# A graph attention layer: the turning product of a finished block's score sums, in three parts in three steps

**Trace summary.** How to read it: one execution, slowest core, us unless ns; L and a number is a source line. 1 busy time by engine, 2 the same in 40 slices (tenths; PEclk the granted TensorE clock), 3 DMA queues, 4 the chain that set the end, 5 groups by cost and what they waited for, 6 DMA issues and landing times.

```text
span 2183.5 us, 39805 instructions
## 1 busy us (share of the span) xinstructions
PE 1787.8 (82%) x10834; PEld 1544.6 (71%) x10834; DVE 1748.6 (80%) x3730; ACT 807.1 (37%) x1872; POOL 1624.1 (74%) x1700
## 2 busy tenths in 40 slices
PE   8878778878888878888888887878888888887786
PEld 7767667667667767767767776766776777776675
DVE  5598878878788787887878878878788787887877
ACT  2443333433333333343333333334334333333416
POOL 7677777777777777777777777777777777777745
PEclk9986767877777776786777777777678677777868
DMA  9876666656666666665665666666666566666654
GB/s 360 276 225 216 204 194 201 218 178 209 215 195 206 195 207 207 202 208 189 209 215 186 202 209 203 199 211 204 197 200 216 180 209 214 194 207 196 218 196 118
DMA packets 191039, 452.42 MB, mean 207 GB/s; under 512 B 91470, under 2 KB 99102, under 8 KB 176928
## 3 DMA queue, kind: packets, MB, share of 16 engines
q0 software_dynamic: 79088, 215.20, 33.0%
q1 hardware_dynamic: 111792, 235.81, 32.0%
HBM read 420.87 MB, written 29.98 MB: 206 GB/s over the span
## 4 chain that ended last, share of the span: by engine, by line
PE 40%; DVE 37%; issue 14%; DVEq 6%; POOL 2%; DMA 1%; ACT 1%; SPq 0%; POOLq 0%; ACTq 0%
PE agg_ps L834 11%; PE aux_ps L846 8%; DVE kq L1144 8%; DVE ssum L1147 8%; PE eh_ps L826 7%; DVE kq L1138 5%; DVE ring L998 5%; PE agg_ps L836 4%; DVEq L1077 4%; PE qe_ps L816 3%; DVE z_live L1097 2%; PE aux_ps L730 2%; DVE z_live L1101 2%; DVE z_live L1088 2%; POOL ring L550 2%
## 5 line engine op out<-in xcount | busy, mean ns | idle before, releaser
L550 POOL DMA_INDIRECT ring<-kv_rows,src_t x1621 | 1542.6, 952 | 503.5 <-issue 480.2
L826 PE MATMUL eh_ps<-we_sb,ea 128*128 128x128 f32 x3328 | 623.5, 347 | 175.4 <-DVE kq L1144 170.0
L826 PEld LDWEIGHTS eh_ps<-we_sb,ea 128*128 128x128 f32 x3328 | 552.6, 251 | 193.9 <-DVE kq L1144 105.8
L834 PE MATMUL agg_ps<-onehot,ring 128*128 128x42 f32 x3328 | 536.7, 322 | 185.3 <-DVE ring L998 184.3
L834 PEld LDWEIGHTS agg_ps<-onehot,ring 128*128 128x128 f32 x3328 | 523.2, 239 | 225.0 <-issue 199.5
L628 ACT ACTIVATE qe_ps<-sclip 128x32 f32<-128x32 f32 x416 | 83.6, 201 | 1268.2 <-DVE sclip L1149 1259.3
L1138 DVE TENSOR_TENSOR kq<-ring,qe_ps 128x512 f32<-128x512 f32 x416 | 279.9, 673 | 239.7 <-PE qe_ps L816 169.4
L1144 DVE TENSOR_TENSOR kq<-kq,eh_ps 128x512 f32<-128x512 f32 x416 | 286.4, 689 | 53.8 <-PE eh_ps L826 10.4
L623 ACT ACTIVATE ohT<-ohT,ones 126x512 bf16<-126x512 bf16 x416 | 300.2, 722 | 13.5
L1147 DVE TENSOR_REDUCE ssum<-kq 128x32 f32<-128x512 f32 x416 | 285.4, 686 | 14.2
L621 ACT ACTIVATE ohT<-rel_wide,minus_w 126x512 bf16<-126x512 bf16 x416 | 294.9, 709 | 0.0
(11 more groups left out here) (146 smaller groups left out, 1034.4 us busy)
## 6 DMA issues: line engine op xcount, KB each, us to landing
ea<-in_edgeT SPq DMA_DIRECT2D x104, 1024.0 KB
rel_wide<-rel_rows SPq DMA_DIRECT2D x104, 512.0 KB, 4.6
ring<-kv_rows,src_t POOLq DMA_INDIRECT x1621
q_win<-q_rows SPq DMA_DIRECT2D x416, 31.5 KB
kv_rows<-ring SPq DMA_DIRECT2D x24, 512.0 KB, 11.7
q_rows<-q_st SPq DMA_DIRECT2D x27, 360.0 KB
ring<-in_xT SPq DMA_DIRECT2D x12, 512.0 KB, 8.1
xq<-in_xT SPq DMA_DIRECT2D x25, 240.0 KB, 3.6
```

The source lines that it names most:

```text
L550: pool.indirect_dma_start(out=kv[:, s, j, :], out_offset=None, in_=kv_rows, in_offset=bass.IndirectOffsetOnAxis(ap=src_t[:, n * TILES + j: ...
L826: last = pe.matmul(eh_ps[s % 2][:, j * P:(j + 1) * P], ea[:, s % EARS, j * P:(j + 1) * P], we_sb[:, :], start=True, stop=True)
L834: pe.matmul(msg_ps[s % 2], kv[:, room_of(s), j, D:KV], onehot[:, s % 8, j, :], start=(j == 0), stop=(j == TILES - 1))
```

**Starting point.**

- time, median of 3 runs: 2185.55 us (2184.82 to 2187.03)
- the profiled execution's own time: 2185.36 us
- its span: 2183.5 us
- PE (TensorE matmul) busy: 1787.8 us, 82%
- DVE (VectorE) busy: 1748.6 us, 80%
- POOL (GpSimd) busy: 1624.1 us, 74%
- ACT (ScalarE) busy: 807.1 us, 37%
- granted TensorE clock, mean: 0.753 of full

**Computes.**

```python
Q, K, V = x @ WQ, x @ WK, x @ WV           # (N, 8, 16)
Eh = edge_attr @ WE                        # (E, 8, 16)
score = exp(clip((K[src] * Q[dst] / sqrt(16) * Eh).sum(-1), -5, 5))
wV = segment_sum(V[src] * score, dst)      # by target node
Z = segment_sum(score, dst)                # (N, 8)
h = x + (wV / (Z + 1e-6)).reshape(N, 128)
h = batch_norm(h) * gamma + beta
out = layer_norm(x + h)
```

**Patch.** The 16 products of `turn_z` are made in three calls: the first quarter of the nodes (4 products) at step 7, the second at step 8, the third and fourth at step 9. The waits stand before the first quarter and the semaphore behind the last. What follows in the turn stands later: the shift by epsilon at step 11 (was 9), the reciprocal at 11 (was 10), the spread at 12 (was 11), the turn back at 13 (was 12), the multiplication into `acc` at 15 (was 14), and the move of the live sums behind step 12 (was 9). The code of the last turn's block behind the loop makes all four quarters at once, as before.

```diff
+Z_STEPS = {7: (0,), 8: (1,), 9: (2, 3)}
-SHIFT = 8
+SHIFT = 11
...
                     if turn != 0:
-                        if u == 9:
+                        if u == 11:
                             z_shift(t, QP)
-                        if u == 11:
+                        if u == 12:
                             z_spread(t, QP)
...
-            def turn_z(t, added, parts):
-                pe.wait_ge(fin_z, 16 * t)
-                pe.wait_ge(agg_added, added)
-                for j in range(TILES):
+            def turn_z(t, added, parts, quarters):
+                if quarters[0] == 0:
+                    pe.wait_ge(fin_z, 16 * t)
+                    pe.wait_ge(agg_added, added)
+                for j in quarters:
                     to = zT_ps[0:parts, j * HEADS:(j + 1) * HEADS]
                     for c in range(TILES):
...
-                last.then_inc(z_turned, 1)
+                if quarters[-1] == TILES - 1:
+                    last.then_inc(z_turned, 1)
...
-                        if u == 7:
-                            turn_z(t, t * SLOTS + LAG, QP)
-                        if u == 12:
+                        if u in Z_STEPS:
+                            turn_z(t, t * SLOTS + LAG, QP, Z_STEPS[u])
+                        if u == 13:
                             turn_back(t, QP)
...
-            turn_z(TURNS, NG, LASTB // TILES)
+            turn_z(TURNS, NG, LASTB // TILES, range(TILES))
...
                     if u == SHIFT + 1:
                         move_z(t)
                     if turn != 0:
-                        if u == 10:
+                        if u == 11:
                             z_reciprocal(t, QP)
-                        if u == 14:
+                        if u == 15:
                             attend(t, t * BLK - BLK, BLK)
```

**After the run.** The edit cost 2.2% of the run time.

The kernel became slower: 2233.8 us (2220.66 to 2242.24, 9 runs) against 2185.95 us (2181.76 to 2188.37, 10 runs), a ratio of 1.0219 with a 95% interval of 1.0196 to 1.0243. The profiled execution of the kernel after has a span of 2226.8 us, 43.3 more than before; its mean granted TensorE clock is 0.692 of full (before: 0.753).

A forecast was written before the change was run, and what follows sets the result against it. The prediction took TensorE to hold VectorE up where the change acts. From 2185.5 us it took 100 us of q product waits and 10 us behind the later move: 2075 us, range 2035 to 2145.

The forecast's parts named there:

- 5.02 us of waiting per turn: VectorE idle for a gathered q product behind the whole burst in TensorE's order; 5.02 x 25 = 126 us, 100 us counted as gained.
- The idea of the split itself: Quarters of about 1.05 us fill TensorE's idle time in a step, so the q product is made a step ahead.
- the forecast sum: Gains over the kernel: 100 us from the q product wait and 10 us behind the later move, off 2185.5 us.
- The two single quarters: First two calls, about 1.05 us each at full clock against 1.8 at half; should cost VectorE nothing.
- the double one: Third call, two quarters: overruns a step by about 1 us; with slow steps behind it costs 1 of the 5.02 us.
- The move, three steps later: Move of the live sums meets a TensorE that has caught up; before, it hid part of the lag.
- 10 us gained behind it: Slow steps behind the move run into the turn's end, where VectorE has more of its own to do: 10 us.
- The way to a slower kernel: Clock falls at the first quarter, nothing hides the lag, 2 us more per turn: 2235 us; chance of slower 0.09.
- price for the quarters, 7.1 us: In the slower case, the quarters cost 7.1 us at half clock, with six slow steps up to the move.

**Why the prediction was wrong.**

**The measured outcome and its main cause.** The kernel became 2.2% slower because the move of the live sums, 5.3 us of VectorE alone, now stands behind step 12, when VectorE has already waited out all of TensorE's lag, while the split product spreads that lag over steps 7 to 12. With the product split and the move behind step 9 as before, the kernel took 2182.8 us; with the move behind step 10, 2186.9 us; behind step 12, 2233.8 us. In all three the shift, the reciprocal, the spread, the turn back and the multiplication stood at their new, later steps, so these are not the cause. With the product in one piece the late move costs nothing either: 2184.9 us, and turns of 78.4 us against 78.2 before. So it is the two together. In the turn read, VectorE waited 2.71 + 4.64 + 0.62 us at steps 10 to 12. With the move behind step 10, a turn read has only the first of these waits (2.73 us); the move does its work in place of the others. Summed over the kernel, VectorE's idle time before the first product of a group rose from 239.7 to 285.0 us, about the 43.3 us that the span grew by.

**All of the 5.02 us of waiting per turn, 126 us in all, was taken to be there to be gained.** This step fails whatever becomes of the others, and it alone rules out the forecast of 2075 us: the sum has no term for GpSimd. GpSimd gathers K and V rows almost without a pause, one gather every 1.25 us, from 72.5 to 2108.4 us in the kernel before, and 75 us of the kernel follow the last one. The last gather starts later than the whole kernel was forecast to end. The page of the kernel before has it: 1621 gathers with 1542.6 us busy and 480.2 us of "issue" idle sum to 2022.8 us, in which GpSimd waits for no other engine, though it counts as only 74% busy. With 15 of the 16 products left out the kernel still took 2180.9 us, and VectorE waited 144.5 us for gathered rows, where it had waited 3.6 in the kernel before. So leaving out nearly the whole product gained no more than 0.4%.

**The idea of the split itself was not wrong.** With the product split and the move behind step 10, the turns took 75.0 us for as long as the gathers were ahead, 3.7 us less than the 78.7 of the same seven turns before; the forecast sum comes to 4.4 us per turn. From about 790 us on VectorE waited for gathered rows instead, the turns took 80.1 us, and the gain was gone by the end.

**The two single quarters were to cost VectorE nothing, the double one and the slow steps behind it 1 us.** Mis-sized: 7.97 us in the turn read. The condition on which it hung, that TensorE stays at its full clock for the quarters, did not hold. The granted clock was 0.96 in the 4 us with the first quarter and 0.50 in the next, and it stayed at 0.50 (1.2 GHz) until about 1108 us, some 30 us. At that level six of a quarter's eight instructions took 1.36 us instead of 0.79, and the matmuls of a step alone filled 4.7 us (1092.24 to 1096.91 in that turn), where VectorE needs 3.6. The second and third call thus fell on an engine that was behind in any case. With the product in one piece and all else as late, the stretch at the half level was about 16 us.

**The move, three steps later, was to meet a TensorE that has caught up**, counted as harmless, with 10 us gained behind it. This is the step that turned the sign. TensorE had indeed caught up, and this was the harm: a move that covers a lag is free, one that comes behind it is not. With the split and the move behind step 9, the move itself waited for the last quarter (141.5 us in all) and VectorE's waits for q products fell to 25.7 us. Whether any of the 10 us was gained at the end of the turn no run separates.

**The way to a slower kernel** that was named, with 2235 us, is nearly what happened: the clock at the half level from the first quarter on, and a move too late to hide the lag. Its 2 us more per turn were 1.9 (80.1 against 78.2 us). Its price for the quarters, 7.1 us, was not: in the turn read the three calls filled 1.02 + 1.79 + 3.57 = 6.38 us, as much as the product in one piece in the kernel before (1057.99 to 1064.37 us). I gave a slower kernel 9%. That was too low, as the chain rested on a clock that in the trace of before had already fallen 1 to 2 us into the same product.

**The clock: what is shown and what is not.** Two theories fell. Narrow columns are not what pulls the clock down: with 12 of the 16 products made 128 columns wide, the clock fell in the first quarter all the same (0.62 in the 4 us with it), and the time was 2239.1 us split and 2194.9 us in one piece. Nor is the product as such: with one product left, the mean granted clock was 0.706, lower than the 0.753 of before, and in the two turns read it fell 3.5 us or more and 9 us or more ahead of the product. (That mean covers the later turns too, in which VectorE waits for rows.) The Trainium skill, in TensorE: Matmul & The Clock Gate, What's actually happening, says that the default state is throttled and activity releases the throttle. By the busy time of its rows, the trace does not agree for this mix of small matmuls: TensorE was busy for 4.00 of 4.00 us in stretch after stretch from 1082 to 1106 us, at 0.50. What makes the chip grant the one level or the other here stays open, and so does why the split lengthened the stretch at the half level. That stretch alone does not make the loss: with the split and the move behind step 9 it was nearly as long, about 27 us in the turn read, and the kernel took 2182.8 us. Whether the loss would exist at a steady full clock no run shows.

**Why the gathers' pace did not show in the kernel before.** The gathers need 1.257 us each and 64 make a turn: 80.4 us, while the turns of the kernel before took 78.2 us on average. The rows of the first ten groups do not go through these gathers (1621 gathers, four to a group, make 406 groups of the 416), so the gathers start ten groups ahead. The kernel before used that lead up slowly and met the gathers in the last turns: its first product of a group waited for gathered rows 4 times, all behind 2060 us, 3.6 us in all. In the kernel after, the turns took 80.1 us and the gathers, at (2102.2 - 74.0) / 1620 = 1.252 us each, 80.1 us per turn as well. So the lead was never used up, rows were never waited for, and the longer turns show in full: the last gather started 124.6 us ahead of the end of the span.

**What to carry to other kernels.**

Before pricing a wait on one pair of engines, look for an engine whose queue never pauses: busy time plus "issue" idle over the span, and where its last instruction stands; no change on the other engines can be forecast to end the kernel earlier than that. An engine's lone work (here the move of the live sums) is free where it stands on its partner's lag, so when a burst is spread over steps, keep that work where the lag is being paid, not behind it. Price a burst at the clock that the trace shows during it, and let the gain hang on a higher clock only if a run shows that the clock stays up.

**What was not expected of the hardware.**

- A gather of 128 rows of 1 KB holds GpSimd for 0.95 us and is followed by 0.30 us in which it waits for nothing that the profile shows, in every kernel of this study: 1.25 to 1.26 us each, in all eight kernels timed here. The Trainium skill, in DMA: Bandwidth & Descriptors, Issuing engine by pattern, assigns indirect transfers to GpSimd; every gather of this trace is issued there, and from the first to the last they take 2036 us of the 2183.5 of the kernel before.
- The mean granted clock does not rise with TensorE's busy share: 0.692 with TensorE 87% busy (the kernel after), 0.706 with 81% (one product left), 0.753 with 82% (before). Products sixteen times as wide changed it little: 0.722 instead of 0.692 split, 0.756 instead of 0.753 in one piece.
- At the half clock a 32-row product 128 columns wide costs only a fifth more than one 8 columns wide (1.63 against 1.36 us for six instructions, that is three products).
